# Two-layer graph attention: row additions moved from VectorE to accumulating DMAs

**Trace summary.** The page is one execution under the profiler, slowest core; times in us unless marked ns, Lnnn a source line. Parts: engine busy times, 40 slices in busy tenths (PEclk is TensorE's granted clock), DMA queues, the critical chain, the costliest instruction groups (busy, mean ns, idle before and its releaser), DMA issues.

```text
span 1947.3 us, 44415 instructions
## 1 busy us (share of the span) xinstructions
PE 1833.1 (94%) x13952; PEld 1761.9 (90%) x13952; DVE 1723.3 (89%) x2883; ACT 1251.0 (64%) x3057; POOL 709.1 (36%) x1162
## 2 busy tenths in 40 slices
PE   5799999999999999999999999999999999999997
PEld 3799998989999899998999989899998999999897
DVE  2789989898888988989898898989989899898997
ACT  5656656686566855668566675666656667576754
POOL 5543506344053431625326152361623515163000
PEclk8899999999999999999999999999999999999999
DMA  7654013540135501355014440154202461000100
GB/s 130 93 63 85 1 33 50 61 98 24 35 50 61 106 16 38 51 60 117 2 44 60 71 92 2 48 75 66 77 2 54 69 82 62 2 23 12 44 23 33
DMA packets 74572, 102.96 MB, mean 53 GB/s; under 512 B 5696, under 2 KB 53568, under 8 KB 74304
## 3 DMA queue, kind: packets, MB, share of 16 engines
q0 software_dynamic: 18432, 33.56, 18.3%
q1 hardware_dynamic: 53568, 62.01, 10.2%
q10 hardware_dynamic: 2304, 4.20, 0.8%
HBM read 183.50 MB, written 16.91 MB: 103 GB/s over the span
## 4 chain that ended last, share of the span: by engine, by line
PE 70%; DVE 15%; issue 8%; DMA 4%; ACT 2%; DVEq 1%; POOL 0%; ACTq 0%; SPq 0%
PE acc L796 19%; PE acc L798 18%; PE acc L797 18%; PE ps_w L756 10%; DVE g_lo L408 6%; DVE g_full L392 5%; DMA x_in<-in_x 3%; PE ps_h L744 2%; ACT g_hi L652 1%; PE acc L756 1%; DVE stat L422 1%; DVE expy L497 1%; DVE v_lo L453 0%; DMA beta_b<-beta_rows 0%; DVE xres L502 0%
## 5 line engine op out<-in xcount | busy, mean ns | idle before, releaser
L796 PE MATMUL acc<-v_hi,g_hi 128*128 128x258 f32 x4096 | 1213.1, 296 | 88.1 <-DVE g_lo L408 73.4
L798 PE MATMUL acc<-v_hi,g_lo 128*128 128x258 f32 x4096 | 1167.5, 285 | 0.0
L797 PE MATMUL acc<-v_lo,g_hi 128*128 128x258 f32 x4096 | 1165.0, 284 | 0.0
L652 ACT ACTIVATE g_hi<-g_full 128x1024 fp32r<-128x1024 f32 x512 | 542.9, 1060 | 583.7 <-PE acc L798 531.5
L796 PEld LDWEIGHTS acc<-v_hi,g_hi 128*128 128x128 f32 x4096 | 783.1, 191 | 114.0 <-DVE g_lo L408 66.4
L392 DVE SCALAR_TENSOR_TENSOR g_full<-beta_b,r_col,adj_t 128x512 f32<-128x512 f32 x1024 | 740.8, 746 | 67.4 <-DMA x_in<-in_x 22.0
L797 PEld LDWEIGHTS acc<-v_lo,g_hi 128*128 128x128 f32 x4096 | 784.2, 191 | 2.1
L798 PEld LDWEIGHTS acc<-v_hi,g_lo 128*128 128x128 f32 x4096 | 782.2, 191 | 0.0
L408 DVE TENSOR_TENSOR g_lo<-g_full,g_hi 128x1024 fp32r<-128x1024 f32 x512 | 626.4, 1223 | 102.2 <-ACT g_hi L652 95.1
L346 POOL TENSOR_TENSOR vareps<-moment,eps 128x1 f32<-128x1 f32 x256 | 131.2, 513 | 784.4 <-DVE moment L428 782.8
L756 PE MATMUL ps_w<-wcat,hcol 128*128 128x258 f32 x960 | 248.4, 381 | 0.0
(11 more groups left out here) (60 smaller groups left out, 1107.4 us busy)
## 6 DMA issues: line engine op xcount, KB each, us to landing
adj_t<-in_adj POOLq DMA_DIRECT2D x128, 256.0 KB, 9.0
xres<-in_x SPq DMA_DIRECT2D x32, 512.0 KB, 8.0
out_x<-xres SPq DMA_DIRECT2D x32, 512.0 KB, 6.1
x_in<-in_x SPq DMA_DIRECT2D x112, 128.0 KB, 3.3
beta_b<-beta_rows SPq DMA_DIRECT2D x16, 768.0 KB, 5.0
beta_b<-beta_rows ACTq DMA_DIRECT2D x16, 256.0 KB, 3.4
wcat<-in_L_gnn_W SPq DMA_DIRECT2D x2, 256.0 KB, 6.4
g_full<-in_L_gnn_a SPq DMA_DIRECT2D x2, 256.0 KB, 7.7
```

What stands on the lines that cost most here:

```text
L652: nc.scalar.activation(g_hi[:, s % GS, :, :], g_full[:, s % GS, :, :], ACT.Copy).then_inc(g_hi_made, 1)
L796: nc.tensor.matmul(acc(c, t)[:, 0:FW], hi, v_hi[:, kt, :], start=(kt == 0), stop=False)
L797: nc.tensor.matmul(acc(c, t)[:, 0:FW], hi, v_lo[:, kt, :], start=False, stop=False)
L798: ins = nc.tensor.matmul(acc(c, t)[:, 0:FW], lo, v_hi[:, kt, :], start=False, stop=(kt == T - 1))
```

**Starting point.**

| what | us |
|---|---|
| median of 3 runs (lowest, highest) | 1948.39 (1946.18, 1952.57) |
| profiled execution: its time, its span | 1949.07, 1947.3 |
| TensorE matmul busy | 1833.1 (94%) |
| VectorE busy | 1723.3 (89%) |
| ScalarE busy | 1251.0 (64%) |
| GpSimd busy | 709.1 (36%) |
| TensorE idle until VectorE's `g_lo` came | 73.4 |

**Task.**

```python
h = maximum(layernorm(x), 0)                 # (8, 2048, 256)
Wh = h @ W                                   # 256 x 256
e = leaky_relu((Wh @ a1)[:, :, None] + (Wh @ a2)[:, None, :], 0.2)
attention = softmax(where(adj > 0, e, -big), axis=2)
h_prime = attention @ Wh
x = x + h_prime                              # layer 0
...
x = x + elu(h_prime)                         # layer 1, same h and h_prime with its own W and a
```

**Change tried.** Both additions into `xres` are issued by GpSimd as DMAs that add to their target, one of 512 KB for each chunk; only the last chunk of all is still added by VectorE. In layer 0 ScalarE scales the rows in place and subtracts one; the layer norm of layer 1 doesn't see such a shift, and layer 1 leaves out the minus one of its ELU in return. In layer 1 the first VectorE pass writes into the kept accumulator. `acc_sb` has two buffers, and waits on the additions go by chunk.

```diff
@@ -107,7 +107,8 @@
         ones = sb("ones", [P, P])
         hmean_b = sb("hmean_b", [P, K2, P])
         wh_mean = sb("wh_mean", [P, 2, FV])
-        acc_sb = sb("acc_sb", [P, TC, FW])
+        acc_sb = sb("acc_sb", [P, 2, TC, FW])
+        minus_one = sb("minus_one", [P, 1])
         expy = sb("expy", [P, 2, F])
         beta_r = sb("beta_r", [T, P])
         stat = sb("stat", [P, 8, 6])
@@ -187,7 +188,9 @@
         acc_done = sem("acc_done")
         acc_kept = sem("acc_kept")
         fix_steps = sem("fix_steps")
-        x1_made = sem("x1_made")
+        scaled_made = sem("scaled_made")
+        x1_added = [sem(f"x1_added{c}") for c in range(NC)]
+        out_added = [sem(f"out_added{c}") for c in range(NC)]
         elu_parts = sem("elu_parts")
         elu_half = sem("elu_half")
         out_made = sem("out_made")
@@ -259,12 +262,15 @@
             def residual(graph, parity, c):
                 if not (isinstance(graph, int) and graph < 2):
                     sp.wait_ge(out_stored[c], 16 * (graph - 1))
-                    sp.wait_ge(out_made, 16 * (graph - 2) + 4 * c + 4)
+                    sp.wait_ge(out_added[c], 16 * (graph - 1))
                 sp.dma_start(xres[:, parity, TC * c:TC * c + TC, :],
                              x_rows[graph, :, TC * c:TC * c + TC, :]).then_inc(res_loaded[c], 16)
 
             def store(graph, parity, c):
-                sp.wait_ge(out_made, 16 * graph + 4 * c + 4)
+                if isinstance(graph, int) and graph == B - 1 and c == NC - 1:
+                    sp.wait_ge(out_made, TC)
+                else:
+                    sp.wait_ge(out_added[c], 16 * (graph + 1))
                 sp.dma_start(out_rows[graph, :, TC * c:TC * c + TC, :],
                              xres[:, parity, TC * c:TC * c + TC, :]).then_inc(out_stored[c], 16)
 
@@ -332,11 +338,23 @@
             nc.gpsimd.memset(minus_half[:], -0.5)
             nc.gpsimd.memset(eps[:], EPS)
             nc.gpsimd.memset(zero[:], 0.0)
+            nc.gpsimd.memset(minus_one[:], -1.0)
             nc.gpsimd.memset(ident_f[:], 0.0).then_inc(consts_made, 1)
             pool.wait_ge(consts_made, 1)
             nc.gpsimd.affine_select(out=ident_f[:], in_=ident_f[:], compare_op=ALU.not_equal, fill=1.0, base=0,
                                     pattern=[[-1, P]], channel_multiplier=1).then_inc(consts_made, 1)
             pool.wait_ge(consts_made, 2)
+
+            def rows_add(ph, c):
+
+                j = 16 * ph.graph + TC * c
+                if ph.layer == 0:
+                    pool.wait_ge(scaled_made, j + TC)
+                    pool.wait_ge(res_loaded[c], 16 * (ph.graph + 1))
+                else:
+                    pool.wait_ge(elu_half, j + TC)
+                pool.dma_start(xres[:, ph.parity, TC * c:TC * c + TC, :], acc_sb[:, c % 2, :, 0:F],
+                               accum_op=ALU.add).then_inc((out_added if ph.layer else x1_added)[c], 16)
 
             def tile_rstd(n, t):
                 j, q = 16 * n + t, t % 8
@@ -367,6 +385,14 @@
                         adj_load_behind(ph.prev, ph.rest_for, NC - 1)
                     if ph.next is not None and s in TILE_AT:
                         tile_rstd(ph.next.p, TILE_AT[s])
+                    if c and ph.layer == 0 and q == NQ - 1:
+                        rows_add(ph, c - 1)
+                    if q == 1 and c >= 2 and ph.layer == 1:
+                        rows_add(ph, c - 2)
+                    if q == 1 and c == 0 and ph.prev is not None and ph.prev.layer == 1:
+                        rows_add(ph.prev, NC - 2)
+                    if q == 1 and c == 1 and ph.prev is not None:
+                        rows_add(ph.prev, NC - 1)
 
             for t in range(T):
                 tile_rstd(0, t)
@@ -375,6 +401,7 @@
                     adj_load(0, 0, 0)
             adj_load(0, 0, 1)
             program(pool, phase)
+            rows_add(closing()[1], NC - 2)
 
 
         @block.vector
@@ -414,7 +441,7 @@
                 elif ph.layer == 0:
                     dve.wait_ge(x_loaded[t % XS], 16 * (T // XS * (ph.graph - 1) + t // XS + 1))
                 else:
-                    dve.wait_ge(x1_made, 16 * ph.graph + t + 1)
+                    dve.wait_ge(x1_added[t // TC], 16 * (ph.graph + 1))
                 wait(dve, rstd_steps, 4 * (16 * ph.p + t - 7))
 
             def tile_stats(ph, t):
@@ -468,39 +495,34 @@
 
                 k = NC * ph.p + c
                 q -= end_shift(ph, c)
+                kept = acc_sb[:, c % 2, :, :]
                 if q == 1:
                     dve.wait_ge(acc_kept, 4 * k + 4)
-                    nc.vector.tensor_scalar(alone[:], acc_sb[:, :, F + 1], 0.0, None,
+                    nc.vector.tensor_scalar(alone[:], kept[:, :, F + 1], 0.0, None,
                                             ALU.is_equal).then_inc(fix_steps, 1)
                 if q == 2:
                     nc.vector.copy_predicated(
-                        acc_sb[:, :, 0:FV], alone[:].unsqueeze(2).broadcast_to([P, TC, FV]),
+                        kept[:, :, 0:FV], alone[:].unsqueeze(2).broadcast_to([P, TC, FV]),
                         wh_mean[:, ph.odd, :].unsqueeze(1).broadcast_to([P, TC, FV])).then_inc(fix_steps, 1)
                 if q == 3:
                     dve.wait_ge(fix_steps, 3 * k + 2)
-                    nc.vector.reciprocal(rden[:], acc_sb[:, :, F]).then_inc(fix_steps, 1)
-                if q in (4, 5) and ph.layer == 0:
-                    if q == 4:
-                        dve.wait_ge(fix_steps, 3 * k + 3)
-                        dve.wait_ge(res_loaded[c], 16 * (ph.graph + 1))
-                    for t in (2 * q - 8, 2 * q - 7):
-                        row = xres[:, ph.parity, TC * c + t, :]
-                        nc.vector.scalar_tensor_tensor(out=row, in0=acc_sb[:, t, 0:F], scalar=rden[:, t:t + 1],
-                                                       in1=row, op0=ALU.mult, op1=ALU.add).then_inc(x1_made, 1)
+                    nc.vector.reciprocal(rden[:], kept[:, :, F]).then_inc(fix_steps, 1)
                 if q in (5, 7) and ph.layer == 1:
 
                     lot = (q - 5, q - 4)
                     j = 16 * ph.graph + 4 * c
                     for t in lot:
                         dve.wait_ge(elu_parts, j + t + 1)
-                        e = expy[:, t % 2, :]
-                        nc.vector.scalar_tensor_tensor(out=e, in0=e, scalar=1.0, in1=acc_sb[:, t, 0:F],
+                        row = kept[:, t, 0:F]
+                        nc.vector.scalar_tensor_tensor(out=row, in0=expy[:, t % 2, :], scalar=1.0, in1=row,
                                                        op0=ALU.min, op1=ALU.add).then_inc(elu_half, 1)
-                    for t in lot:
-                        dve.wait_ge(elu_half, j + t + 1)
-                        row = xres[:, ph.parity, TC * c + t, :]
-                        nc.vector.scalar_tensor_tensor(out=row, in0=expy[:, t % 2, :], scalar=-1.0, in1=row,
-                                                       op0=ALU.add, op1=ALU.add).then_inc(out_made, 1)
+
+            def last_rows(ph, c):
+                j = 16 * ph.graph + 4 * c
+                for t in range(TC):
+                    dve.wait_ge(elu_half, j + t + 1)
+                    row = xres[:, ph.parity, TC * c + t, :]
+                    nc.vector.tensor_tensor(row, acc_sb[:, c % 2, t, 0:F], row, ALU.add).then_inc(out_made, 1)
 
             def phase(ph):
                 for s in range(STEPS):
@@ -574,6 +596,7 @@
             for q in range(NQ):
                 chunk_ready(last, NC - 1, q)
                 chunk_end(last, NC - 1, q)
+            last_rows(last, NC - 1)
 
 
         @block.scalar
@@ -660,15 +683,15 @@
             def acc_keep(ph, c):
 
                 k = NC * ph.p + c
-                late, at = before(ph, c)
-                if late is not None:
-                    act.wait_ge(out_made if late.layer else x1_made, 16 * late.graph + 4 * at + 4)
+                user, at = (ph, c - 2) if c >= 2 else (ph.prev, c + 2)
+                if user is not None:
+                    act.wait_ge((out_added if user.layer else x1_added)[at], 16 * (user.graph + 1))
                 for n, t in enumerate(KEEP_ORDER):
                     if t < TC - 1:
                         act.wait_ge(acc_done, 3 * k + t + 1)
                     else:
                         act.wait_ge(pair_done, NQ * (k + 1))
-                    nc.scalar.activation(acc_sb[:, t, :], acc(c, t)[:, 0:FW], ACT.Copy).then_inc(acc_kept, 1)
+                    nc.scalar.activation(acc_sb[:, c % 2, t, :], acc(c, t)[:, 0:FW], ACT.Copy).then_inc(acc_kept, 1)
 
             def elu(ph, c, q):
                 k = NC * ph.p + c
@@ -676,10 +699,17 @@
                 act.wait_ge(fix_steps, 3 * k + 3)
                 for t in (q - 3, q - 2):
                     if t >= 2:
-                        act.wait_ge(out_made, j + t - 1)
```

(18 more changed lines are left out.)

**Forecast.** TensorE was taken to set the pace, VectorE close behind. Of about 47 us lost over twelve loop phases, about 19 would come back, giving 1929 us, 8 times in 10 between 1902 and 1966; faster 0.62, same 0.13, slower 0.25.

**After the run.** Change in run time: +0.27%.

The changed kernel takes 1952.54 us (median of 20 runs), the kernel before 1947.08 us in as many: a ratio of 1.0027, 95% interval 1.0020 to 1.0034. It became slower by some 5.5 us.

The account below looks back on a forecast made before the run.

Parts of the forecast that it names:

- the additions' latency: Additions on the software queue behind the adjacency loads: 15 to 20 us each; buffer wanted again after some 25 us.
- VectorE as the limit: Loop steps that also end a chunk: VectorE falls behind, TensorE loses about 47 us over twelve phases; about 19 taken back.
- ScalarE's room: Layer-0 chunks: 128 scalings at 501 ns, 64 us, mostly fit as ScalarE is about 78 of 118 us busy.
- The feared loss: Accumulating transfer over 25 us behind four adjacency pieces; accumulator copy and TensorE wait, 1 us in some 60 chunks: about 2008 us.

**Why the prediction was wrong.**

**The main cause.** The kernel became slower, 1952.5 against 1947.1 us, because one of the new accumulating DMAs is in flight when the loop jumps back. It is layer 0's addition of chunk 2, issued in the phase's last step; its packets keep all DMA engines full for 3.4 us, and VectorE's wait after the jump grows from 1.0-1.3 to 3.8-4.1 us at each of five jumps. With that one addition issued two steps later, past the jump, and nothing else changed, the kernel took 1945.3 us: 7.2 us came back, more than the loss. Three plain transfers of 512 KB at the same place in the old kernel, with no other change, cost it 13.7 us, while a single one, whose packets take only about 1.5 us of the engines, cost nothing. So it is full DMA engines at the jump, not the adding, that delays it. The forecast didn't price the jump at all: it counted the additions' latency and left out when they run.

The Trainium skill's page "Runtime: NRT & Kernel Launch", section "Instruction fetch mechanics", says that a taken branch out of the engine's instruction window has to fetch its target by DMA before the engine goes on. The trace agrees: at the jumps it shows packets of DMA queues that it calls "instruction", and TensorE's branch took 4.3 to 4.5 us at each of the five jumps of the kernel before, 0.1 us where it leaves the loop. From VectorE's branch to its first instruction behind the jump it took 2.8 to 3.1 us before and 4.9 to 5.2 us after, and in both it goes on 1.3 to 1.6 us after the first such packet has ended; in the changed kernel no such packet started between that branch and the last 0.2 us of the addition. Which engine a packet belongs to isn't recorded; it is read from these times.

**VectorE as the limit: the step that failed.** The forecast found TensorE short of its best window by about 47 us over the loop, laid it to VectorE's lag in the steps that end a chunk, and took 19 us of it back. There was no such pool. With both of VectorE's additions cut from 256 to 8 columns in the old kernel, and nothing put in their place, it took 1936.4 us, 10.6 us less; the shortened additions still take 42.4 of 103.7 us, but in the loop's layer-1 phases, where ScalarE has no new work, doing all of them by DMA, away from the jump, made a phase no shorter than that (119.1 against 119.0 us, 120.3 before).

The windows had been compared with one outside the loop that loads no x rows, and 118 us fall differently on the steps there. Phase for phase, a layer-1 phase of the loop took 120.3 us before, and the layer-1 phase just behind the loop 115.9; 3.5 of these 4.4 us lie in one step, the tenth, in which VectorE waits for x rows. A layer-0 phase with a jump took 117.3 us, the one that leaves the loop without a jump 116.3, and the difference lies in its last step. Over the loop that is some 32 us, nearly all of it at the x rows and the jump, and little in the steps that end a chunk. The change left the wait for x rows at 22 us in all. A busy share of 91% told nothing of either. In most other steps of the loop the starts of `g_lo`, VectorE's last result of a step, lie equally far apart in both kernels, to 0.1 us; where VectorE gains half a microsecond in each of two steps, the third gives it back. Its freed time went into waiting for ScalarE, 95.1 to 164.3 us. A clear gain came in the last phase, 2.2 us, where nothing is prepared and VectorE is the busier of the two.

**ScalarE's room: mis-sized.** The forecast spread 64 us of scaling over a ScalarE that is 66% busy and let it be late "now and then". The scalings take 596 ns each, not 501, and those of chunk 2 fall into the steps in which ScalarE also prepares the next phase's values. There a `g_hi`, the rounded weights of a step, came every 2.9 us before, with a wait for TensorE ahead of it, and every 3.4 us with the scaling and no wait at all. Cutting the scaling to 8 columns, with the addition past the jump, brought 1945.3 down to 1937.4 us.

**The shares.** Each against the kernel before in its own comparison, the changed kernel is 5.5 us slower, with the addition past the jump 1.8 us faster, with the scaling cut as well 9.1 us faster. So the jump cost 7.2 us and the part of the scaling that was cut 7.3 us, and 9.1 us is what moving the additions gives without them. These shares add up to the 5.5 us by the way they are made; what checks them is the run in the old kernel with VectorE's additions cut to 8 columns and no transfers, which gained 10.6 us.

**The feared loss didn't come.** The strongest way to lose was seen in the transfers' latency: over 25 us behind the adjacency loads, with the copies of the accumulators waiting. They landed in 5.8 us (the forecast had estimated 15 to 20), the longest took 12.1 us, and no copy waited for one. The transfers did harm in another way, by the moment at which one of them runs.

**What to carry to other kernels.**

Before taking work off an engine that is "nearly full", cut that work out and time the kernel: a run with the additions reduced to 8 columns would have shown a gain of 10.6 us where 19 were forecast, before anything was moved. Compare phase with phase rather than windows of equal length. Look at where a loop jumps back, and keep large transfers, accumulating ones above all, out of the last step before it. Even the kernel before has one there: ScalarE's load of 256 KB of factors for the next phase (`beta_b`). At each of its five jumps the 16 KB instruction packet after which TensorE goes on started within the last 0.2 us of that load. Whether TensorE's jump gets shorter when the load is moved was not tested. And place moved work by the steps it falls into: an engine with a third of its time free on the mean had none in the two steps that got the work.

**What the runs showed of the hardware.**

- An accumulating transfer of 512 KB from SBUF to SBUF occupies the DMA engines longer than a plain one from SBUF to HBM: 528 packets against 144, and by the share of GpSimd's queue (30.1% after, 18.3% before, over 63 transfers) some 3.65 us of all 16 engines each, where the packets of the plain one add up to about 1.5 us.
- At the loop's jump back TensorE stood still for 2.5 to 2.8 us in the kernel before, 4.4 to 4.6 us in the changed one and 4.6 to 4.9 us behind three plain transfers. Its granted clock was then 0.50 for some microseconds after four of the five jumps before and after all five in the changed kernel, so the loss is larger than the wait.
- After VectorE's branch at the jump the next packet of the DMA queues called "instruction" started 1.0 to 1.3 us later in the kernel before, and 3.1 to 3.2 us later, as the accumulating transfer ended, in the changed one.
- ScalarE's Identity with a bias and a scale from SBUF took 596 ns for 128x256, its Exp and Relu with a scale 502 ns, and the same Identity on 128x8 still 388 ns.
